# Routing logits as eight extra columns of an attention's projections, with the tiles routed in four batches during its loop

**Profile.** How to read it: one execution, slowest core, us unless ns; L and a number is a source line. 1 busy time by engine, 2 the same in 40 slices (tenths; PEclk the granted TensorE clock), 3 DMA queues, 4 the chain that set the end, 5 groups by cost and what they waited for, 6 DMA issues and landing times. The chain is left out here.

```text
span 1886.9 us, 47701 instructions
## 1 busy us (share of the span) xinstructions
PE 1719.3 (91%) x17932; PEld 1439.3 (76%) x17932; DVE 1405.2 (74%) x5039; ACT 528.1 (28%) x916; POOL 137.7 (7%) x182
## 2 busy tenths in 40 slices
PE   3999995789999999999999999999877999997586
PEld 2888885568888888888888888888765888887554
DVE  5677775958888888888888888887936878885333
ACT  1444442421132123212311221132002444443121
POOL 2000000000000000000000000000002111100624
PEclk7999996889999999999999999999888999997588
DMA  8111113830000000000000000000012122210231
GB/s 277 59 50 50 50 42 127 68 30 2 18 19 9 12 19 19 3 18 19 20 2 19 19 19 3 18 14 11 4 34 64 54 91 83 81 52 18 75 109 56
DMA packets 66574, 81.90 MB, mean 43 GB/s; under 512 B 16059, under 2 KB 57989, under 8 KB 65878
## 3 DMA queue, kind: packets, MB, share of 16 engines
q1 hardware_dynamic: 54518, 58.27, 11.9%
q0 software_dynamic: 7712, 16.88, 3.0%
q10 hardware_dynamic: 4160, 4.19, 0.7%
HBM read 59.05 MB, written 25.30 MB: 45 GB/s over the span
## 5 line engine op out<-in xcount | busy, mean ns | idle before, releaser
L842 PE MATMUL pe_ps_o<-pe_up,pb_hid 128*128 128x256 f32 x2048 | 449.9, 381 | 1.4 <-DVE pb_hid L1084 1.4
L842 PEld LDWEIGHTS pe_ps_o<-pe_up,pb_hid 128*128 128x128 f32 x2048 | 388.1, 191 | 53.5 <-DVE pb_hid L1084 1.6
L924 ACT ACTIVATE pb_hid<-pe_ps_h,pe_back 128x512 f32<-128x512 f32 x256 | 175.8, 687 | 435.7 <-PE pe_ps_h L819 435.7
L819 PE MATMUL pe_ps_h<-pe_x_hi,pe_down_hi 128*128 128x256 f16 x1024 | 282.5, 276 | 4.3 <-issue 3.3
L819 PE MATMUL pe_ps_h<-pe_x_hi,pe_down_lo 128*128 128x256 f16 x1024 | 281.1, 274 | 4.9 <-issue 4.9
L819 PE MATMUL pe_ps_h<-pe_x_lo,pe_down_hi 128*128 128x256 f16 x1024 | 281.2, 275 | 0.0
L1084 DVE TENSOR_TENSOR pb_hid<-pb_hid,pe_ps_w 128x512 f32<-128x512 f32 x256 | 164.4, 683 | 113.5 <-PE pe_ps_w L832 113.0
L362 PEld LDWEIGHTS a_ps_v<-a_vals_bd,a_pT 128*128 128x128 f32 x1280 | 184.8, 190 | 30.7 <-issue 2.1
L362 PE MATMUL a_ps_v<-a_vals_bd,a_pT 128*128 (+1 forms) x1280 | 190.1, 279 | 0.2
L832 PEld LDWEIGHTS pe_ps_w<-pe_cols,pe_rows 64*128 64x128 f16 x8192 | 132.7, 97 | 74.9 <-issue 74.5
L338 PE MATMUL a_ps_s<-a_keys_bd,a_qT 128*128 (+1 forms) x512 | 176.7, 427 | 2.7 <-DVE a_pr L549 2.3
(11 more groups left out here) (209 smaller groups left out, 2328.0 us busy)
## 6 DMA issues: line engine op xcount, KB each, us to landing
slots_d<-in_blank SPq DMA_DIRECT2D x1, 4160.0 KB, 66.3
re_taken<-slots_d SPq DMA_DIRECT2D x8, 520.0 KB, 7.3
a_x_all<-in_x ACTq DMA_DIRECT2D x4, 1024.0 KB, 14.7
a_xr<-in_x SPq DMA_DIRECT2D x32, 128.0 KB, 2.1
a_xa<-in_x POOLq DMA_DIRECT2D x32, 128.0 KB, 2.3
pb_hid<-in_down SPq DMA_DIRECT2D x1, 4096.0 KB, 18.3
x<-a_xo SPq DMA_DIRECT2D x32, 128.0 KB, 1.7
pe_x<-x SPq DMA_DIRECT2D x16, 256.0 KB, 2.9
```

Source lines behind the costliest of these rows:

```text
L819: last = pe.matmul(ps_h[:, g % 2, j, :], w_part[:, c, f, :], x_part[:, p, c, :], start=(c == 0 and n == 0), stop=(c == DC - 1 and n == 2))
L842: last = pe.matmul(ps_o[:, q, :], hid[:, p, f, q * P:(q + 1) * P], up[:, f, :], start=(f == 0), stop=(f == NF - 1))
L924: act.activation(hid[:, p, 2 * g:2 * g + 2, :], ps_h[:, g % 2], ACT.Gelu, scale=back[:, 0:1]).then_inc(hid_ready, 1)
```

**Old kernel.**

- time, median of 3 runs: 1882.79 us (1882.63 to 1883.7)
- profiled execution: 1888.77 us, span 1886.9 us
- busy: TensorE (PE): 1719.3 us, 91%
- busy: VectorE (DVE): 1405.2 us, 74%
- busy: ScalarE (ACT): 528.1 us, 28%
- busy: GpSimd (POOL): 137.7 us, 7%
- mean granted TensorE clock: 0.941

**Reference program.**

```
x = x + xattn(layernorm(x), ctx, ctx, mask, W_q, W_k, W_v, W_o)   # 16 heads of 16, 77 keys
z = layernorm(x).reshape(N, 256)                  # N = 4096, E = 8, C = N // E = 512
logits = z @ Wr + br
probs = softmax(logits)
gate, idx = max(probs), argmax(probs)
mask = one_hot(idx, E)
pos = int(cumsum(mask, axis=0) * mask)            # place of a row within its expert
mask = mask * (pos < C)                           # rows past the capacity are dropped
combine = gate * mask * one_hot(pos, C)
expert_in = einsum("nd,nec->ecd", z, combine)
h = relu(expert_in @ W1 + b1)
eo = h @ W2 + b2
x = x + einsum("ecd,nec->nd", eo, combine)
```

**Modification.**

`Wr` is put beside `W_q` as columns 256 to 263, and the product of `W_o` and `Wr`, made once ahead of the loop, beside `W_o`. The query projection and the output projection are thereby 264 columns wide, and the sum of their last eight columns (the first divided by the scale of the attention's layer norm) gives the logits of a tile before the mean and the scale of its new norm are put in. The turned queries move to another PSUM bank, and the steps of the second attention are all unrolled. Tiles 0 to 13, 14 to 23 and 24 to 27 are routed (scale, logits, choice, count, rank, place) on VectorE at the ends of steps 15 to 30 of the attention, and tiles 28 to 31 behind it. The scale comes from integer and multiply instructions on VectorE, with no square root on ScalarE. GpSimd scatters the tiles of the first batch from step 22 of its own order on, two a step, and the rest at the end. The expert stage no longer normalises, transposes or routes.

```diff
-        wq, wk, wv, wo = (sb(n, [P, DC, D]) for n in ("wq", "wk", "wv", "wo"))
+        DR = D if route is None else D + E8
+        wk, wv = (sb(n, [P, DC, D]) for n in ("wk", "wv"))
+        wq, wo = (sb(n, [P, DC, DR]) for n in ("wq", "wo"))
...
+            if route:
+                for i in range(-3, TILES + 1):
+                    step(i, 0, i)
+                return
...
+        turned_q = ps_q[:, 1] if route is None else ps_m[:, 0]
...
+            if route:
+                sp.dma_start(wq[:, :, D:DR], route.wr_d).then_inc(consts, 16)
+                sp.dma_start(pr[:, 1, :, 0:D], route.wo_d).then_inc(consts, 16)
...
+            if route:
+                for i in range(TILES - 2):
+                    pool.wait_ge(y_ready, i + 1)
+                    pool.wait_ge(mask_ready, i + 1)
+                    load(i + 2, i % 2)
+                    route.scatter(pool, i)
+                for i in range(TILES - 2, TILES):
+                    route.scatter(pool, i)
+                return
...
+            if route:
+                route.project(pe, wq, pr, ps_w).then_inc(proj_ready, 1)
+                n += 1
...
-                            last = pe.matmul(ps_q[:, 0].rearrange("p c t -> p (c t)"), yoT[:, 0, k, :], wq[:, k, :],
+                            last = pe.matmul(q_flat[:, 0:DR], yoT[:, 0, k, :], wq[:, k, :],
...
+                    if route and i in COUNTED:
+                        route.tally(pe, COUNTED[i], ps_w)
                     for k in range(DC):
-                        last = pe.matmul(ps_w[:, 0:D], yoT[:, 1, k, :], wo[:, k, :], start=(k == 0), stop=(k == DC - 1))
+                        last = pe.matmul(ps_w[:, 0:DR], yoT[:, 1, k, :], wo[:, k, :], start=(k == 0), stop=(k == DC - 1))
...
+            if route:
+                pe.wait_ge(res_done, TILES)
+                route.tally(pe, LAST_BATCH, ps_w).then_inc(route.counted, 1)
...
-                    act.activation(qT[:, c % 2], ps_q[:, 1], ACT.Copy).then_inc(q_copied, 1)
...
+                    act.activation(qT[:, c % 2], turned_q, ACT.Copy).then_inc(q_copied, 1)
...
+                if route and i - 1 in CHOSEN:
+                    route.exps(act, CHOSEN[i - 1])
...
+            if route:
+                route.exps(act, LAST_BATCH)
...
+            if route:
+                route.begin(dve, mv, scale)
...
+            if route:
+                dve.wait_ge(proj_ready, n + 1)
+                dve.tensor_copy(wo[:, :, D:DR], ps_w[:, 0:DC * E8].rearrange("p (c e) -> p c e", c=DC))
+                dve.tensor_copy(route.total[:], ps_w[:, DC * E8:(DC + 1) * E8]).then_inc(proj_used, 1)
+                n += 1
...
+                if route:
+                    dve.tensor_scalar(route.part[:, j, :], q_flat[:, D:DR], route.spread[:, j:j + 1], None, ALU.mult)
...
+                    if route:
+                        if i in COUNTED:
+                            route.take_counts(dve, COUNTED[i], ps_w)
+                        dve.tensor_tensor(route.raw[:, i - 1, :], ps_w[:, D:DR], route.part[:, i - 1, :], ALU.add)
...
+                    dve.tensor_copy(mv[:, bass.ds(i - 1, 1), :], ag[:].unsqueeze(1)).then_inc(stats, 1)
+                if route and i in RATED:
+                    dve.wait_ge(stats, i * 3)
+                    route.rates(dve, RATED[i], mv)
+                if route and i in CHOSEN:
+                    route.logits(dve, CHOSEN[i], mv)
+                    route.choose(dve, CHOSEN[i])
+                if route and i in COUNTED:
+                    route.rank(dve, COUNTED[i])
+                if route and i in PLACED:
+                    route.place(dve, PLACED[i])
...
+            if route:
+                dve.wait_ge(stats, TILES * 3)
+                route.rates(dve, LAST_BATCH, mv)
+                route.logits(dve, LAST_BATCH, mv)
+                route.choose(dve, LAST_BATCH)
+                dve.wait_ge(route.counted, 1)
+                route.take_counts(dve, LAST_BATCH, ps_w)
+                route.rank(dve, LAST_BATCH)
+                route.place(dve, LAST_BATCH)
...
-BATCH = 8
+MEAN, FACTOR, GATE, NUMBER = range(D, ROW)
+BATCHES = ((0, 14), (14, 24), (24, 28), (28, 32))
+LAST_BATCH = len(BATCHES) - 1
+RATED = {15: 0, 25: 1, 28: 2}
+CHOSEN = {16: 0, 26: 1, 29: 2}
+COUNTED = {18: 0, 27: 1, 30: 2}
+PLACED = {19: 0, 28: 1, 30: 2}
+SCATTERED = {**{22 + k: (2 * k, 2 * k + 1) for k in range(7)}, 30: range(14, 28), 31: range(28, 32)}
...
+    def begin(self, dve, mv, scale):
+
+        dve.memset(self.ones[:], 1.0).then_inc(self.ones_ready, 1)
+        for w in self.within:
+            self.settle(dve, dve.memset(w[:], 1.0))
+            dve.memset(w[:, :, 0:1], 0.0)
+        dve.tensor_copy(self.mean2[:], mv[:, :, 0])
+        self.settle(dve, dve.reciprocal(self.spread[:], scale[:]))
+
+    def project(self, pe, wq, wo_rows, ps):
+
+        for c in range(DC):
+            for k in range(DC):
+                pe.matmul(ps[:, c * E8:(c + 1) * E8], wo_rows[:, 1, k, c * P:(c + 1) * P], wq[:, k, D:D + E8],
+                          start=(k == 0), stop=(k == DC - 1))
+        pe.wait_ge(self.ones_ready, 1)
+        for k in range(DC):
+            last = pe.matmul(ps[:, DC * E8:(DC + 1) * E8], self.ones[:], wq[:, k, D:D + E8], start=(k == 0), stop=(k == DC - 1))
+        return last
+
+    def rates(self, dve, b, mv):
+
+        at = slice(*BATCHES[b])
+        scale, va, half, t = self.scale[:, at], self.va[:, at], self.half[:, at], self.t[:, at]
+        self.settle(dve, dve.tensor_scalar(va, mv[:, at, 1], LN_EPS, None, ALU.add))
+        dve.tensor_scalar(half, va, -0.5, None, ALU.mult)
+        self.settle(dve, dve.tensor_scalar(t.bitcast(I32), va.bitcast(I32), 1, None, ALU.logical_shift_right))
+        self.settle(dve, dve.tensor_scalar(scale.bitcast(I32), t.bitcast(I32), -1.0, float(0x5F3759DF), ALU.mult, ALU.add))
+        for k in range(3):
+            self.settle(dve, dve.tensor_tensor(t, scale, scale, ALU.mult))
+            self.settle(dve, dve.tensor_tensor(t, t, half, ALU.mult))
+            self.settle(dve, dve.scalar_tensor_tensor(scale, t, 1.5, scale, ALU.add, ALU.mult))
+
+
+    def logits(self, dve, b, mv):
+
+        lo, hi = BATCHES[b]
+        at, wide = slice(lo, hi), [P, hi - lo, E8]
+        t, lg = self.dm[:, at], self.lg[:, at]
+        if b == 0:
+            dve.wait_ge(self.small_loaded, 16 * self.needed)
+        self.settle(dve, dve.tensor_tensor(t, self.mean2[:, at], mv[:, at, 0], ALU.subtract))
+        self.settle(dve, dve.tensor_tensor(lg, self.total[:].unsqueeze(1).broadcast_to(wide), t.unsqueeze(2).broadcast_to(wide), ALU.mult))
+        self.settle(dve, dve.tensor_tensor(lg, lg, self.raw[:, at], ALU.add))
+        self.settle(dve, dve.tensor_tensor(lg, lg, self.scale[:, at].unsqueeze(2).broadcast_to(wide), ALU.mult))
+        self.settle(dve, dve.tensor_tensor(lg, lg, self.br[:].unsqueeze(1).broadcast_to(wide), ALU.add))
+        dve.tensor_copy(self.rows[:, at, MEAN], mv[:, at, 0])
+        dve.tensor_copy(self.rows[:, at, NUMBER], self.number[:, at])
+
+    def choose(self, dve, b):
+
+        lo, hi = BATCHES[b]
+        at, wide = slice(lo, hi), [P, hi - lo, E8]
+        iota_b = self.iota[:].unsqueeze(1).broadcast_to(wide)
+        mx, d, eq, first = self.mx[:, at], self.d[:, at], self.eq[:, at], self.first[:, at]
+        self.settle(dve, dve.tensor_reduce(mx, self.lg[:, at], AX.X, ALU.max))
+        dve.tensor_tensor(d, self.lg[:, at], mx.unsqueeze(2).broadcast_to(wide), ALU.subtract).then_inc(self.d_ready, 1)
+        dve.wait_ge(self.d_ready, b + 1)
+        self.settle(dve, dve.scalar_tensor_tensor(eq, d, 0.0, iota_b, ALU.is_equal, ALU.mult))
+        self.settle(dve, dve.tensor_reduce(first, eq, AX.X, ALU.min))
+        dve.tensor_tensor(self.oh[:, at], first.unsqueeze(2).broadcast_to(wide), iota_b, ALU.is_equal).then_inc(self.oh_ready, 1)
+
+    def exps(self, act, b):
+
+        at = slice(*BATCHES[b])
+        act.wait_ge(self.d_ready, b + 1)
+        act.activation(self.ex[:, at], self.d[:, at], ACT.Exp).then_inc(self.ex_ready, 1)
+
+    def tally(self, pe, b, ps):
+
+        lo, hi = BATCHES[b]
+        n = (hi - lo) * E8
+        if b == 0:
+            pe.wait_ge(self.small_loaded, 16 * self.needed)
+        pe.wait_ge(self.oh_ready, b + 1)
+        flat = self.oh[:, lo:hi].rearrange("p t e -> p (t e)")
+        pe.matmul(ps[:, D + E8:D + E8 + n], self.upper[:], flat, start=True, stop=True)
+        return pe.matmul(ps[:, D + E8 + n:D + E8 + 2 * n], self.ones[:], flat, start=True, stop=True)
+
+    def take_counts(self, dve, b, ps):
+
+        n = (BATCHES[b][1] - BATCHES[b][0]) * E8
+        self.settle(dve, dve.tensor_copy(self.counts[:, 0:2 * n], ps[:, D + E8:D + E8 + 2 * n]))
+
+    def rank(self, dve, b):
+
+        lo, hi = BATCHES[b]
+        at, n = slice(lo, hi), hi - lo
+        tot, inc, pos = (self.batch(b, t) for t in (self.tot, self.inc, self.pos))
+        upto, whole = self.count_of(b, 0), self.count_of(b, 1)
```

(260 more changed lines are left out.)

11 lines of the change are left out of this document (2 added, 9 removed).

**After the run.** Change in run time: -1.6%.

The changed kernel takes 1853.68 us (median of 4 runs, 1851.54 to 1854.62) where the kernel before takes 1883.24 us beside it: a ratio of 0.9839, with a 95% interval of 0.9822 to 0.9856, or 29.6 us less. The prediction said 1848 us, 1835 to 1862 us.

A forecast was written before the change was run, and what follows sets the result against it. TensorE was taken to bound the second attention, and an unoverlapped 76.6 us stretch to follow it. Saving 55 us there, less 19 to 20 us of costs, gave 35 us gained: about 1848 us, range 1835 to 1862 us.

The forecast's parts named there:

- the gap: Between the second attention's last statistics and the first expert's input: 76.6 us without overlap, to become about 22 us, 55 us less.
- bursts of VectorE: Ends of attention steps: routing three batches takes nine runs of 2 to 4.5 us, 28 us in all; TensorE loses about 15 us.
- a slack of 1.3 us: Attention steps: about 1.3 us of each delay to the next step's softmax is absorbed before TensorE loses time.
- the 17 us forecast: Second attention's loop, lengthening: about 2 us for wider projections and about 15 us that TensorE loses to routing.
- eight more columns: Two projections in the second attention, widened from 256: about 2 us more over 32 tiles.
- unrolling costs nothing that shows: The 36 unrolled steps: no cost for them was counted in the forecast sum.
- The slow case: Unrolling 36 steps costs each over 1 us; at 1.5 us a step, 54 us, about 1902 us; chance of slower 0.04.
- the last batch's tail: Behind the attention: routing 10.5 us, four scatters 5.1 us, landing 2.2 us, read-back 3.7 us; about 22 us.
- the set-up costs 2 us: Ahead of the attention's loop: two more loads and products cost about 2 us.

**Why the prediction was right, and the 6 us by which it was short.**

The main cause: between the last statistics of the second attention and the first input of the experts lay 76.8 us in which routing, scatters and read-back ran with no attention beside them. The change routes and scatters 28 of 32 tiles while the attention runs, and takes the normalising, the transposing and the logits' products out of the stretch; it then lasts 26.9 us. For that it pays 18.0 us in the attention's loop and 2.7 us in the set-up. Together that is 29.2 us gained, and the runs show 29.6 us (1883.24 to 1853.68 us).

- **That the gap was the place to look at: right.** With all four batches routed behind the loop, and the new columns kept, the gap is 64.6 us and the kernel takes 1875.55 us, 0.6% less than before. The placement in the loop gives 37.7 us in the gap and costs 16.5 us in the loop; the rest of the gain, some 8 us by the traces, comes from the work on tiles that left the expert stage.
- **That bursts of VectorE hold TensorE up by their length less a slack: right in its mechanism, with luck in its sum.** The forecast had nine bursts, 28 us in all, a slack of 1.3 us for each and about 15 us lost. By its own terms the loss would be 16.3 us, and the rows that it named for the slack show 0.89 and 0.93 us of idle time. Nine bursts hold the scores up, 22.8 us long in all; the slack is 0.9 to 1.2 us in eight of them and 0.2 us in the last (a burst of 2.26 us, a wait of 2.03), and TensorE waits 13.4 us for the softmax. So the bursts were put 5 us too long and their slack too large, which partly cancel, and the loop's 18.0 us lie near the 17 us forecast only with 3 us that no term foresaw. With the first batch's routing cut into seven smaller bursts its share of those waits falls from 4.6 to 1.55 us and the loop by 2.9 us.
- **That eight more columns cost about 2 us, and that unrolling costs nothing that shows: right as far as the two were measured together.** With the bursts out of the loop it is 1.5 us longer than before. The slow case that was named, over 1 us a step for unrolling, did not come.
- **That the last batch's tail would be 22 us: too short by 5 us, and this is the term that was mis-sized.** The forecast counted VectorE's routing (10.5 us, 9.7 measured), four scatters, a landing of 2.2 us and a read-back of 3.7 us, as in the trace of the kernel before. There the scatters stood behind the border of the stages. In the changed kernel they stand in front of it, and the border waits for GpSimd's drain, which ends 7.6 us after the last scatter's issue, at 1757.75 us; the read-back starts at 1757.97. With only those four scatters moved behind the border, the read-back begins when the last one lands and the gap is 20.55 us, 6.4 us shorter.
- **That the set-up costs 2 us: 2.7 us measured.**

The rest of the loop's cost, 3 us of the 16.5 that the bursts took, shows when the steps are compared with those of the kernel that routes behind the loop. Each of the seven steps with a burst and no counting product is 0.16 to 0.19 us longer than its wait explains, 1.2 us in all; the three steps with counting products are 1.5 us longer together, beyond their waits. Why a step with a burst takes that extra 0.17 us is open.

What GpSimd's drain waits for was not tried. It was 3.9 us at an earlier border, 6.37 us behind loads alone in the kernel before, and 11.05 us in the changed kernel, where it began while the last scatters were still being issued. The two improvements, the last scatters behind the border and the smaller bursts, were not run together.

**What to carry to other kernels.**

Where a serial stretch lies between two stages, all but its last batch can be pulled into the stage ahead; here the bound engine lost each burst's length above a slack of about 1.1 us, and pieces near that length cost a third of what longer ones did. The border itself is to be looked at too: GpSimd's last scatters in front of it took 1.28 us each to issue and 7.6 us more to drain, and issuing the last four behind it shortened the stretch by 6.4 us.

**What the runs showed of the hardware.**

GpSimd's drain at the border ended 7.6 us after the issue of its last indirect scatter had ended: at 1757.75 us after 1750.14 in the changed kernel (a drain of 11.05 us), and at 1780.7 us after 1773.15 with all 32 scatters behind the loop (17.8 us). With the last four scatters moved behind the border it ended 7.3 us after the last scatter ahead of it (1746.7 after 1739.4), 2.1 us before the border was passed. The drains of VectorE at the same line took 0.2 us. The scatters themselves had landed long before: the last four of the changed kernel took 2.2 us from issue to landing (2.17 us in the chain with four scatters behind the border).

The Trainium skill, in "DMA: Bandwidth & Descriptors", section "Anatomy of one DMA — SWDGE (gpsimd) path", gives about 2.0 us and the bytes over 436 GB/s for one transfer on this path. For 128 rows of 1,040 bytes that is an estimate of 2.3 us by that page, and the 2.2 us of this trace agree.
